# Decoder attention on one core: eight heads a group instead of four, centring on GpSimd, a new static order

**Profile.** One profiled execution on the slowest core, in us unless ns is written; L12 is line 12 of the kernel. 1 busy time (PEld: TensorE's weight loads), 2 busy tenths in 40 slices (PEclk: granted clock), 3 DMA queues, 4 the chain that ended last, 5 costly groups with the idle time before them and its releaser, 6 DMA issues. The chain is left out here.

```text
span 2434.5 us, 80834 instructions
## 1 busy us (share of the span) xinstructions
PE 2364.2 (97%) x21424; PEld 1895.9 (78%) x21424; DVE 1856.4 (76%) x9690; ACT 1892.5 (78%) x7833; POOL 1238.5 (51%) x2059
## 2 busy tenths in 40 slices
PE   7699999999999999999999999999999999999977
PEld 5568788787787887877878878778788787787866
DVE  3568778878887788788877887888878878888754
ACT  2278888888888888888888888888888888888852
POOL 1345555555555555555555555555555555555531
PEclk9899999999999999999999999999999999999987
DMA  7633333444333444333444333444333444333320
GB/s 164 142 76 94 91 89 91 117 121 99 89 91 91 115 119 101 91 91 89 116 111 107 91 91 91 115 111 109 91 89 91 111 114 110 89 91 91 91 66 27
DMA packets 500763, 241.37 MB, mean 99 GB/s; under 512 B 69628, under 2 KB 492644, under 8 KB 500708
## 3 DMA queue, kind: packets, MB, share of 16 engines
q1 hardware_dynamic: 500628, 240.28, 40.0%
q10 hardware_dynamic: 80, 0.49, 0.1%
HBM read 31.89 MB, written 1.05 MB: 14 GB/s over the span
## 5 line engine op out<-in xcount | busy, mean ns | idle before, releaser
L1483 POOL TENSOR_TENSOR L_probs<-L_probs,L_part 128x512 f32<-128x512 f32 x384 | 400.0, 1042 | 549.0 <-DVE L_part L1625 549.0
L1365 ACT ACTIVATE L_probs<-L_masked,L_least 128x128 f32<-128x128 f32 x1536 | 595.0, 394 | 3.2 <-DVE L_least L1605 3.2
L1365 ACT ACTIVATE L_c_probs<-L_c_masked,L_c_least 128x120 f32<-128x120 f32 x1536 | 583.8, 386 | 0.7 <-DVE L_c_least L1605 0.7
L1483 POOL TENSOR_TENSOR L_c_probs<-L_c_probs,L_c_part 128x480 f32<-128x480 f32 x384 | 381.7, 994 | 221.7 <-DVE L_c_part L1629 221.7
L1605 DVE CUSTOM_DVE_ANT_0 L_masked<-bank,L_sa_mask_now 128x128 f32<-128x128 f32 x1536 | 354.4, 287 | 160.3 <-PE bank L1157 155.3
L1605 DVE CUSTOM_DVE_ANT_0 L_c_masked<-bank,L_ca_mask_now 128x120 f32<-128x120 f32 x1536 | 337.0, 274 | 0.0
L1365 ACT ACTIVATION_READ_ACCUMULATOR L_probs<-L_masked,L_least 128x1 f32 x1536 | 296.5, 193 | 0.0
L1365 ACT ACTIVATION_READ_ACCUMULATOR L_c_probs<-L_c_masked,L_c_least 128x1 f32 x1536 | 294.5, 192 | 0.0
L1634 DVE STREAM_TRANSPOSE L_blocks<-L_probs 128x512 f32<-128x512 f32 x384 | 266.5, 694 | 26.9 <-issue 21.3
L1634 DVE STREAM_TRANSPOSE L_c_blocks<-L_c_probs 128x512 f32<-128x512 f32 x384 | 268.3, 699 | 2.2 <-POOL L_c_probs L1483 2.2
L1157 PE MATMUL bank<-L_keys_now,L_cqT 64*128 64x120 f32 x3072 | 262.8, 290 | 1.2 <-issue 1.1
(11 more groups left out here) (164 smaller groups left out, 4496.0 us busy)
## 6 DMA issues: line engine op xcount, KB each, us to landing
L_pT<-L_blocks SPq DMA_DIRECT2D x1536, 64.0 KB, 2.2
L_c_pT<-L_c_blocks SPq DMA_DIRECT2D x1536, 64.0 KB, 2.2
comb_q<-in_caqT SPq DMA_DIRECT2D x6, 512.0 KB, 4.8
comb_o<-in_L_xattn_ca_ow SPq DMA_DIRECT2D x6, 512.0 KB, 5.9
L_cq<-L_cq_all SPq DMA_DIRECT2D x12, 256.0 KB, 2.4
L_sa_wo<-in_L_xattn_sa_ow SPq DMA_DIRECT2D x6, 512.0 KB, 3.9
L_co<-L_co_all SPq DMA_DIRECT2D x6, 512.0 KB, 3.2
L_w<-in_L_xattn_ff_w SPq DMA_DIRECT2D x12, 256.0 KB, 2.8
```

What stands on the lines that cost most here:

```text
L1365: last = nc.scalar.activation(probs[g % 2][:, j, :, 0:w], masked[g % 2][:, j, :].rearrange("q (b c) -> q b c", b=BLK), ACT.Exp, bias=least ...
L1483: nc.gpsimd.tensor_tensor(these, these, over, ALU.mult).then_inc(ready[g], 1)
```

**Old kernel.**

| | before |
|---|---|
| median of 3 runs | 2437.86 us (2437.0 to 2438.96) |
| profiled execution, its own time | 2437.27 us |
| span of the profile | 2434.5 us |
| PE busy | 2364.2 us, 97%, 21424 instructions |
| ACT busy | 1892.5 us, 78%, 7833 instructions |
| DVE busy | 1856.4 us, 76%, 9690 instructions |
| POOL busy | 1238.5 us, 51%, 2059 instructions |
| granted TensorE clock, the decoder's slices | 0.9 of full speed or more |
| GpSimd tensor_tensor 128x128, mean of one | 0.46 us |
| GpSimd power 128x1, mean of one | 0.57 us |

**Task.**

```python
def _ln(x, g, b, eps=1e-05):
    m = jnp.mean(x, axis=-1, keepdims=True)
    v = jnp.mean(jnp.square(x - m), axis=-1, keepdims=True)
    return (x - m) / jnp.sqrt(v + eps) * g + b
...
def _mha(s, t, kv_w, q_w, o_w, o_b, mask):
    kv = s @ kv_w
    k, v = jnp.split(kv, 2, axis=-1)
    q = t @ q_w
    k, v, q = (_heads(k), _heads(v), _heads(q))
    scores = jnp.einsum('bhqd,bhkd->bhqk', q, k) * D ** (-0.5)
    scores = jnp.where(mask[:, None] == 0, jnp.float32(-1000000000.0), scores)
    attn = jax.nn.softmax(scores, axis=-1)
    o = jnp.einsum('bhqk,bhkd->bhqd', attn, v)
    o = o.transpose(0, 2, 1, 3).reshape(t.shape[0], t.shape[1], H * D)
    return o @ o_w + o_b
...
def step(t, p):
    skv, sq, sow, sob, ckv, cq, cow, cob, w1, b1, w2, b2, pg, pb = p
    tn = _ln(t, norm_g, norm_b)
    t = _mha(tn, tn, skv, sq, sow, sob, tgt_mask) + t
    tn = _ln(t, norm_g, norm_b)
    t = _mha(src, tn, ckv, cq, cow, cob, src_mask) + t
    tn = _ln(t, pg, pb)
    t = t + (jax.nn.relu(tn @ w1 + b1) @ w2 + b2)
    return (t, None)
```

**Patch.**

- Scores of both attentions are written eight heads at a time into the same two banks (`HH = H // 2`), so four stages of scores a step become two for each attention. VectorE still masks, ScalarE still exponentiates and GpSimd still normalises four heads at a time.
- Values are multiplied eight heads at a time: the self-attention's matmuls are the same ones, twice as many between two waits; the cross-attention's have 512 columns instead of 256, and half as many. The copies out of PSUM are 512 wide, half as many.
- Reciprocals, block turns and moves take eight heads; each of the moves has twice the bytes.
- The subtraction of the mean and the multiplication by the reciprocal deviation of all three layer norms go from one VectorE instruction to two GpSimd instructions.
- The self-attention's turn uses the cross-attention's bank, the owners of the bank tables and some copies' engines change, and all engines' lists are ordered anew, with offsets from -3 to 2.

```diff
         masked = [buf(f"masked{i}", [S, GH, S]) for i in range(2)]
-        probs = [buf(f"probs{i}", [S, GH, BLK, 32]) for i in range(2)]
+        probs = [buf(f"probs{i}", [S, HH, BLK, 32]) for i in range(2)]
         c_masked = [buf(f"c_masked{i}", [S, GH, SC]) for i in range(2)]
-        c_probs = [buf(f"c_probs{i}", [S, GH, BLK, 32]) for i in range(2)]
-
-
-        blocks = [buf(f"blocks{i}", [S, BLK, GM * GH, 32]) for i in range(MOVES)]
-        c_blocks = [buf(f"c_blocks{i}", [S, BLK, GM * GH, 32]) for i in range(MOVES)]
-
-
-        pT = [buf(f"pT{i}", [S, BLK, GM * GH, 32]) for i in range(MOVES)]
-        c_pT = [buf(f"c_pT{i}", [S, BLK, GM * GH, 32]) for i in range(MOVES)]
+        c_probs = [buf(f"c_probs{i}", [S, HH, BLK, 32]) for i in range(2)]
+
+
+        blocks = [buf(f"blocks{i}", [S, BLK, HH, 32]) for i in range(2)]
+        c_blocks = [buf(f"c_blocks{i}", [S, BLK, HH, 32]) for i in range(2)]
+
+
+        pT = [buf(f"pT{i}", [S, BLK, HH, 32]) for i in range(2)]
+        c_pT = [buf(f"c_pT{i}", [S, BLK, HH, 32]) for i in range(2)]
...
-        s_users = ((1, masked_done[1], 0),
-                    (2, masked_done[2], 0),
-                    (3, masked_done[3], 0),
-                    (0, masked_done[0], 1))
-
-        cs_users = ((0, cmasked_done[0], -2),
-                    (1, cmasked_done[1], -2),
-                    (2, cmasked_done[2], -2),
-                    (3, cmasked_done[3], -2))
-
-        pv_users = (("sa_outputs3", oT_ready[3], -1),
-                    ("sa_turn", sa.tnT_ready, 1),
-                    ("sa_outputs0", oT_ready[0], 0),
-                    ("sa_outputs1", oT_ready[1], 0),
-                    ("sa_outputs2", oT_ready[2], 0))
+        s_users = ((1, masked_done[3], 1),
+                    (0, masked_done[1], 2))
+
+        cs_users = ((0, cmasked_done[1], -1),
+                    (1, cmasked_done[3], -1))
+
+        pv_users = (("sa_outputs1", oT_ready[1], 0),
+                    ("sa_outputs0", oT_ready[0], 1))
 
         cpv_users = (("ca_outputs1", coT_ready[1], -3),
-                    ("ca_outputs2", coT_ready[2], -3),
-                    ("ca_outputs3", coT_ready[3], -3),
+                    ("sa_turn", sa.tnT_ready, 2),
                     ("ff_turn", ff.tnT_ready, -3),
-                    ("ca_turn", ca.tnT_ready, -1),
+                    ("ca_turn", ca.tnT_ready, 0),
                     ("ca_outputs0", coT_ready[0], -2))
 
-        pj_users = ((("value0", v_ready[0], 0),
-                    ("sa_project", sa_out, -1),
-                    ("key0", k_ready[0], 1),
-                    ("query0", q_ready[0], 1),
+        pj_users = ((("value0", v_ready[0], 1),
+                    ("sa_project", sa_out, 0),
+                    ("key0", k_ready[0], 2),
+                    ("query0", q_ready[0], 2),
                     ("up", hid_ready, -3),
-                    ("ca_query0", cq_ready[0], -1)),
-                    (("query1", q_ready[1], 0),
-                    ("ca_query1", cq_ready[1], -2),
-                    ("value1", v_ready[1], 0),
-                    ("ca_project", ca_out, -3),
-                    ("key1", k_ready[1], 1),
-                    ("down", ff_out, -3)))
+                    ("ca_query0", cq_ready[0], 0)),
+                    (("ca_project", ca_out, -3),
+                    ("key1", k_ready[1], 2),
+                    ("ca_query1", cq_ready[1], -1),
+                    ("query1", q_ready[1], 2),
+                    ("down", ff_out, -3),
+                    ("value1", v_ready[1], 2)))
...
                     def sa_move(i, k):
 
-                        need(blocks_ready[GM * i + GM - 1], k)
-                        need(pv_done[GM * i + GM - 1], k - 1)
+                        need(blocks_ready[i], k)
+                        need(pv_done[i], k - 1)
                         for b in range(BLK):
                             sp.dma_start(pT[i][:, b, :, :], blocks[i][32 * b:32 * b + 32, :, :, :]).then_inc(pT_in[i], 16)
...
-                    def scores(bank, g, keys, queries, w, done):
-
-                        for j in range(2):
-                            p = 2 * g + j
+                    def scores(bank, i, keys, queries, w, done):
+
+                        for j in range(HH // 2):
+                            p = HH // 2 * i + j
                             for e in range(2):
                                 rows = slice(e * D, (e + 1) * D)
                                 last = nc.tensor.matmul(bank[e][:, j * w:(j + 1) * w], queries[rows, p, :], keys(rows, p),
                                                         start=True, stop=True)
-                        last.then_inc(done[g], 1)
-
-                    def sa_scores(g, k):
-
-                        need(q_ready[g // 2], k)
-                        need(k_ready[g // 2], k)
-                        free(s_users, g)
-                        scores(s_b, g, lambda rows, p: kT[rows, p, :], qT, S, sc_done)
-
-                    def ca_scores(g, k):
-                        need(cq_ready[g // 2], k)
+                        last.then_inc(done[i], 1)
+
+                    def sa_scores(i, k):
+
+                        need(q_ready[i], k)
+                        need(k_ready[i], k)
+                        free(s_users, i)
+                        scores(s_b, i, lambda rows, p: kT[rows, p, :], qT, S, sc_done)
+
+                    def ca_scores(i, k):
+                        need(cq_ready[i], k)
                         need(keys_set, k)
-                        free(cs_users, g)
-                        scores(cs_b, g, lambda rows, p: keys_now[rows, :], cqT, SC, csc_done)
-
-                    def sa_outputs(g, k):
-
-                        wait(pe, pT_in[g // GM], moved[k])
-                        need(v_ready[g // 2], k)
-                        free(pv_users, f"sa_outputs{g}")
-                        for j in range(GH):
-                            h, e = g * GH + j, j % 2
+                        free(cs_users, i)
+                        scores(cs_b, i, lambda rows, p: keys_now[rows, :], cqT, SC, csc_done)
+
+                    def sa_outputs(i, k):
+
+                        wait(pe, pT_in[i], moved[k])
+                        need(v_ready[i], k)
+                        free(pv_users, f"sa_outputs{i}")
+                        for j in range(HH):
+                            h, e = i * HH + j, j % 2
                             last = nc.tensor.matmul(pv_b[e * D:(e + 1) * D, (j // 2) * S:(j // 2 + 1) * S],
-                                                    v[:, h * D:(h + 1) * D], pT[g // GM][:, :, g % GM * GH + j, :], start=True, stop=True)
-                        last.then_inc(pv_done[g], 1)
-
-                    def ca_outputs(g, k):
-                        wait(pe, cpT_in[g // GM], moved[k])
+                                                    v[:, h * D:(h + 1) * D], pT[i][:, :, j, :], start=True, stop=True)
+                        last.then_inc(pv_done[i], 1)
+
+                    def ca_outputs(i, k):
+                        wait(pe, cpT_in[i], moved[k])
                         need(vals_set, k)
-                        free(cpv_users, f"ca_outputs{g}")
-                        pairs = c_pT[g // GM][0:SC, :, g % GM * GH:(g % GM + 1) * GH, :].rearrange("k i (j e) c -> k e j i c", e=2)
+                        free(cpv_users, f"ca_outputs{i}")
+                        pairs = c_pT[i][0:SC, :, :, :].rearrange("k i (j e) c -> k e j i c", e=2)
                         for e in range(2):
-                            last = nc.tensor.matmul(cpv_b[e * D:(e + 1) * D, 0:2 * S], ctx_vals[:, :],
-                                                    pairs[:, e], start=True, stop=True)
-                        last.then_inc(cpv_done[g], 1)
+                            last = nc.tensor.matmul(cpv_b[e * D:(e + 1) * D, :], ctx_vals[:, :], pairs[:, e], start=True, stop=True)
+                        last.then_inc(cpv_done[i], 1)
...
-                def sa_output_copy(g, k):
-
-                    need(pv_done[g], k)
+                def sa_output_copy(i, k):
+
+                    need(pv_done[i], k)
                     need(o_done, k - 1)
-                    copy(oT[:, 2 * g:2 * g + 2, :], pv_b[:, 0:2 * S].rearrange("p (j q) -> p j q", j=2)).then_inc(oT_ready[g], 1)
-
-                def ca_output_copy(g, k):
-                    need(cpv_done[g], k)
+                    copy(oT[:, 4 * i:4 * i + 4, :], pv_b[:, :].rearrange("p (j q) -> p j q", j=4)).then_inc(oT_ready[i], 1)
...
-                    def rstd(st, k):
+                    def centre(st, k):
 
                         held(st.mv_done, k)
+                        held(st.turned, k - 1)
                         nc.gpsimd.tensor_scalar(st.ve[:, :], st.mv[:, 1:2], LN_EPS, None, ALU.add).then_inc(st.ve_done, 1)
+                        nc.gpsimd.tensor_tensor(st.z[:, :], rows_of(n + k), st.mv[:, 0:1].to_broadcast([S, E]), ALU.subtract).then_inc(st.centred, 1)
```

(177 more changed lines are left out.)

320 lines of the change are left out of this document (103 added, 217 removed).

**Predicted.** The prediction took TensorE to bound the decoder: 2437.9 us, less 85 for eight group starts fewer a turn, plus 13 (some 8 for filling and draining, 5 for new waits), gave 2366 us, range 2335 to 2425.

**Outcome.** The kernel now needs 6.3% less time.

| | before | after |
|---|---|---|
| median | 2438.41 us (2437.0 to 2442.45) | 2286.28 us (2278.92 to 2292.18) |
| profiled execution, its own time | 2437.27 us | 2284.94 us |
| span | 2434.5 us | 2283.2 us |
| instructions of PE | 21424 | 20656 |
| one turn of the loop, median of 95 | 23.18 us | 21.58 us |

The ratio is 0.9372, with a 95% interval of 0.9342 to 0.9402: faster by 6.3%, 152 us, where 72 us was forecast. The turn became 1.60 us shorter, and 96 x 1.60 = 154 us: the whole gain lies in the loop. What is left outside it, the other modules, the fill and the drain, is 2438.4 - 96 x 23.18 = 213 us before and 2286.3 - 96 x 21.58 = 215 us after.

A forecast was written before the change was run, and what follows sets the result against it.

The forecast's parts named there:

- TensorE bounds the decoder, and the other engines follow: Decoder loop: TensorE busy 100 of 100 us; VectorE and ScalarE stay below 20 us in a turn of 22.3.
- What the change takes from TensorE is the start of a group, its waits and its first weight load, at 0.11 us each, eight of them a turn: TensorE in the loop: eight group starts fewer a turn at 0.11 us each, 0.88 us a turn, 85 us in 96.
- The 0.19 us that was read as a start: TensorE's timeline before: sixteen instructions took 1.79 us, eight of the next group 0.99; eight more cost 0.80, a start 0.19.
- No column of matmul work goes: TensorE in the decoder: the change takes no column of matmul work away.
- New waits of TensorE, 5 us in all: TensorE under the change: 5 us left in the forecast for its new waits.
- Coarser groups and one more stage give back 8 us at the ends: Filling and draining the pipeline: coarser groups and one more stage cost some 8 us, an estimate.
- The way to the other side, a static order that makes TensorE wait for masks or copies,: TensorE's loop: waiting 1.3 us a turn makes turns 23.6 us, time about 2480 us; chance of slower 0.18.

**Why the prediction was right in its direction and wrong in its cause and size.**

**The main cause.** TensorE bounds the loop, and each time it goes over from one tile shape to another (full array, 64 rows, 64 columns) it loses 0.14 to 0.21 us. The order that puts both attentions' scores side by side, and both attentions' values, cuts these changes from 18 to 6 in a turn. Call matmuls of one shape that follow one another a stretch, and the time from one start to the next within it the pitch: what a stretch takes above its pitch sums to 3.25 us in the 18 stretches of a turn of the kernel before. At this price twelve changes are worth 2.2 us a turn; 0.6 us comes back as gaps at other places; 1.60 us a turn is left, 154 us in 96 turns, of 152 us measured. The runs that show it are those that undo this alone: exchanging two stages that stand next to each other in TensorE's list, with every group, copy and other engine's list left as in the kernel after, goes to 8 changes of shape and from 2286.3 to 2313.3 us; with 13 changes the time is 2432.3 us, close to the 2438.4 us of before, though some 30 us of that are waits that the moved stages brought. The Trainium skill, TensorEngine Tiling (Array Packing), section Key Properties, says: "Changing tiling mode (not just tile) drains the TensorE". The traces agree that time is lost at every such change, and they give the price for this kernel; that a drain is what takes it, no run here shows. Nor was it tried whether groups of four heads in such an order would do as well.

**"TensorE bounds the decoder, and the other engines follow": right.** Busy shares of VectorE and ScalarE stayed at 81 and 84 of 100 us, GpSimd rose from 53 to 68, and TensorE's row stayed full. With the centring put back on VectorE alone the time was 2290.2 us, within the spread of the kernel after, 2278.9 to 2292.2 us: this part of the change was neither a gain nor a loss.

**"What the change takes from TensorE is the start of a group, its waits and its first weight load, at 0.11 us each, eight of them a turn": wrong, and this is the step that failed.** The 0.19 us that was read as a start belonged to a neighbour of another shape: a group of the full array followed by one of 64 columns was set against one followed by its own shape. With the same eight starts a turn put back, a counted semaphore and three repeated waits in the middle of each stage of scores and values, the kernel took 2287.8 us, and 0.11 us each would have made it 2371. Waits whose semaphores have already been counted are worked off while the array is still busy with earlier instructions: in one turn of the trace of the kernel after, those of the cross-attention's values (worked off at 1104.27), the self-attention's scores (1104.39) and the cross-attention's scores (1106.10) stand 0.7, 1.7 and 0.9 us ahead of the group's first weight load. The first weight load hides as well: across the join of two full-array groups the pitch stays 0.112 us. So the unit of the loss was taken wrong: the change removes eight starts of a group, but twelve changes of shape, and these cost 0.18 us and not 0.11. Eight times 0.11 gave 85 us; twelve times 0.18 gives 207 us, less some 55 us of the gaps named below. That the direction came out right was therefore luck as far as the mechanism goes: the prediction took the new order for a risk alone, and it is the new order that made the kernel faster: with groups of eight and a mixed order it took 2432.3 us.

**"No column of matmul work goes": right.** The pitch inside a stretch is the same in both traces, 0.11 us an instruction in the full shape. The cross-attention's values with 512 columns have half as many instructions at twice the pitch.

**"New waits of TensorE, 5 us in all": too small.** The stretches of the full shape lie 0.32 and 0.65 us above their pitch, where one without such gaps has 0.20: 0.57 us a turn, some 55 us, against the 5 us forecast. Most of them are waits for something that comes at the last moment. The second half of the queries waits for ScalarE's copy out of the bank it takes over, feed_up for VectorE's, the second half of the keys for VectorE's addition out of its bank: TensorE's wait ends 0.03 us behind the copy, in each of some 50 turns for the queries and the keys, and the next weight load starts 0.08 us later. So 16 instructions of the queries take 1.95 us (1115.66 to 1117.61), eight of feed_up with the wait of ca_turn behind them 1.07 (1117.61 to 1118.68) and 16 of the keys 1.85 (1112.81 to 1114.66), where 16 and 8 without a gap take 1.78 and 0.89. The wait of ca_turn is for the centring on GpSimd, which ends 0.05 us ahead of its weight load. The last 0.1 us stands at the end of the turn, ahead of the first group of values, where TensorE's queue works off the loop's branch and register instructions (1102.97 to 1104.03); that these make the gap is read from the order and not tried by a run of its own.

**"Coarser groups and one more stage give back 8 us at the ends": too large.** Everything outside the 96 turns takes 213 us before and 215 us after.

**The way to the other side, a static order that makes TensorE wait for masks or copies,** didn't come true here, but the experiments show that it is real: exchanging two pairs of neighbours instead of one made VectorE free a bank late and cost 42 us on top of the 68 us of four changes of shape (2396.4 us), and the kernel before, with two changes of shape fewer but two groups of values moved together, got slower, 2467.3 us, as its two new waits cost 0.66 us a turn and the shapes gave 0.36.

**What to carry to other kernels.**

On a TensorE that is full, read the time from the start of one stretch to the start of the next, and group it by the shape of the tile: stages of one shape put next to each other save 0.14 to 0.21 us at each change that goes. Groups split by waits on semaphores that had been counted in time cost nothing here; a wait for a copy that ends together with the group before cost 0.07 to 0.11 us each. Moving a stage to stand beside its like is worth it only where its bank and its input are free at the new place: two changes of shape saved were lost again to a bank that came late.

**What the runs showed of the hardware.**

- A change between the full array, 64 rows and 64 columns costs 0.14 to 0.21 us, by the stretches of one shape: 0.14 to 0.15 for the 64 columns, 0.19 to 0.21 for the other two. It shows twice, in the pitch across the change (0.20 to 0.21 us instead of 0.11) and in the first pair of the new shape (0.21 us instead of 0.112; for the 64 columns 0.16 instead of 0.11).
- The stages of one shape join without a loss even when they write another bank, load other weights and wait for other semaphores: 0.112 us across ca_project and the turn behind it. Where the semaphore was counted only as the last matmul before had started, 0.07 to 0.11 us were lost: the second half of the queries, whose copy was counted at 1116.47, with the last matmul before at 1116.46, the weight load at 1116.58 and the first matmul at 1116.61.
- 24 more waits a turn in TensorE's queue, on semaphores that had been counted, made a turn of 21.57 us against 21.58.
- TensorE's busy time says nothing of this loss. From 200 to 1000 us, at a granted clock of 1.00, its matmul rows were busy for 799.67, 799.06 and 798.15 us of 800 at 23.18, 21.88 and 21.58 us a turn, and the weight loads for 640.90, 662.96 and 670.10.
